# An adaLN block on one core: packed scan columns, two expert pairs spread by TensorE, x over two queues, no filler in the scan

## The diff under test

Tokens are loaded in another order: segment s goes to partition h * 64 + s and column j * 128 of that partition, so that after the transposition column k * 64 + s holds token 8 s + k, and the 64 columns of a step lie side by side. The two partition halves of x are loaded over the queues of SyncE and ScalarE, with one semaphore for each two batches; each output batch is stored in two halves. The filler product of the scan is left out (those ahead of the scan and after it stay). For the first batch the routing weights of pairs 0 and 1 are spread by a TensorE product with a selection matrix and evicted by ScalarE; pairs 2 to 7 get a DMA for each half pair with a semaphore of their own, and groups 2 and 3 follow as before. The preparations for the second batch (z, its transposition, logits, weights) and the zero experts of the first move to later pairs of the first batch, and the residual sum of the second batch now waits on GpSimd until z of the first is made on VectorE.

```diff
-            for k in range(4):
-                sp.dma_start(x_all[:, 2 * k:2 * k + 2, :, :].rearrange("p b j d -> p (b j) d"),
-                             x[2 * k:2 * k + 2].rearrange("b (j p) d -> p (b j) d", p=P)).then_inc(in_x if k else in_x0, 16)
+            for b in range(B):
+                sp.dma_start(x_all[0:HALF, b, :, :], x_halves[b, 0]).then_inc(in_x[b // 2], 16)
...
+            for b in range(2):
+                act.dma_start(x_all[HALF:P, b, :, :], x_halves[b, 1]).then_inc(in_x[0], 16)
...
+                    if n == 0 and g == 0:
+                        for k in range(EARLY, FIRST):
+                            for e2 in range(2):
+                                sp.dma_start(route_w[k // GROUP][e2 * INNER:(e2 + 1) * INNER, k % GROUP, :],
+                                             kept_w[par, 1 + 2 * k + e2:1 + 2 * k + e2 + 1, :]
+                                             .broadcast_to([INNER, 512])).then_inc(in_early[k - EARLY], 16)
...
             pool.wait_ge(res_done, RES_ALL)
             prepare_rstd(0)
+            pool.wait_ge(z_done, 1)
             prepare_x1(1)
...
-                a.activation(H[:, k::SEG_LEN], bank[:, SCAN[n % 2], 0:COLS], ACT.Tanh).then_inc(step_h, 1)
+                a.activation(H4[:, :, k, :], by_group(bank[:, SCAN[n % 2], 0:COLS]), ACT.Tanh).then_inc(step_h, 1)
...
                         prepare_weights(0)
+                        for k in range(EARLY):
+                            act.wait_ge(early_mm, k + 1)
+                            a.activation(route_w[0][:, k, :], bank[:, EARLY_B[k], :], ACT.Identity).then_inc(early_done, 1)
...
+                    if not has_prev and p == 1:
+                        prepare_z(1)
-                    if has_next and p == 1:
+                    if has_next and p == (1 if has_prev else 4):
                         prepare_h2(c + 1, 1 - par)
...
             prepare_exp(0)
-            prepare_z(1)
             experts(0, 0, False, True, True)
...
-                    v.tensor_tensor(h_in[:, :], H[:, k::SEG_LEN], delta[:, k + 1::SEG_LEN], ALU.mult).then_inc(step_in, 1)
+                    v.tensor_tensor(by_group(h_in[:, :]), H4[:, :, k, :], delta4[:, :, k + 1, :], ALU.mult).then_inc(step_in, 1)
...
-                keep_warm(bank[:, SCAN[n % 2], :], 1, 256)
-                seed(dst, slice(k, None, SEG_LEN), False)
+                seed(by_group(dst), drive4[:, :, k, :], False)
                 side(n - 1)
...
                         prepare_weights(0)
+                        pe.wait_ge(weight_t_done, 1)
+                        for k in range(EARLY):
+                            mm(bank[:, EARLY_B[k], :], early_own[:, k, :], weight_t, start=True, stop=True).then_inc(early_mm, 1)
...
-                    if has_next and p == 0:
+                    if has_next and p == (0 if has_prev else 3):
                         prepare_zt(c + 1)
-                    if has_next and p == (3 if has_prev else 4):
+                    if has_next and p == (3 if has_prev else 5):
                         prepare_logits(c + 1, 1 - par)
```

More of the change, by code:

```diff
@@ L86, in adaln_block @@
         zero_bf = sb("zero_bf", [P, P], BF16)
+        early_own = sb("early_own", [E_R + 1, 2, P])
         c_row = sb("c_row", [B, P])
@@ L134, in adaln_block @@
         H = sb("H", [P, GROUPS * T])
+        H4, delta4, drive4 = (t.rearrange("p (g k s) -> p g k s", g=GROUPS, k=SEG_LEN)
+                              for t in (H[:, :], delta, drive))
         h_in = sb("h_in", [P, COLS])
@@ L163, in adaln_block @@
         LEAD = 2
+        EARLY = 2
+        FIRST = 2 * GROUP
+        EARLY_B = (PREP_B, DOWN_B)
         LAG = 3 + LEAD
@@ L199, in adaln_block @@
         in_small = sem("in_small")
-        in_x0 = sem("in_x0")
-        in_x = sem("in_x")
+        in_x = [sem(f"in_x{k}") for k in range(B // 2)]
         in_affine = sem("in_affine")
@@ L263, in adaln_block @@
         in_route = [sem(f"in_route{g}") for g in range(PAIRS // 4)]
+        in_early = [sem(f"in_early{k}") for k in range(FIRST - EARLY)]
+        early_mm = sem("early_mm")
+        early_done = sem("early_done")
         silu_done = sem("silu_done")
@@ L294, in adaln_block @@
         out_dma = sem("out_dma")
-        out_tiles = out.rearrange("b (j p) d -> b p j d", p=P)
+        HALF = P // 2
+        x_halves = x.rearrange("b (s j h) d -> b h s j d", j=NT, h=2)
+        out_halves = out.rearrange("b (s j h) d -> b h s j d", j=NT, h=2)
         gu_view = gate_up[0:E_R].rearrange("(pair e2) (gu i) h -> e2 gu i pair h", e2=2, gu=2)
@@ L299, in adaln_block @@
         N_SETUP_CONST = 11
+        N_X = 4
         LOW, GONE = -3.0e38, 3.0e38
@@ L308, in wait_apart, with by_group, by_step @@
         def wait_apart(eng, s, value):
-            if not isinstance(value, int):
-                eng.wait_ge(in_x, 16 * 3)
             eng.wait_ge(s, value)
+        def by_group(t):
+            return t.rearrange("p (g s) -> p g s", g=GROUPS)
+        def by_step(t):
+            return t.rearrange("p (g o s) -> p g o s", g=GROUPS, o=1)
         def row(k, b):
@@ L372, in leave @@
                 sp.wait_ge(out_ready, c + 1)
-                sp.dma_start(out_tiles[bass.ds(c, 1)].rearrange("a p j d -> p (a j) d"), out_sb[:, :, :]).then_inc(out_dma, 16)
+                for h in range(2):
+                    sp.dma_start(out_halves[c, h], out_sb[h * HALF:(h + 1) * HALF, :, :]).then_inc(out_dma, 16)
             def spread_weights(n, par):
@@ L381, in spread_weights @@
                     wait(sp, act_done, (n - 1) * PAIRS + GROUP * (g + 1))
-                    for e2 in range(2):
+                    if n == 0 and g == 0:
[4 more added lines that the diff above has]
+                                             .broadcast_to([INNER, 512])).then_inc(in_early[k - EARLY], 16)
+                    for e2 in range(2 if n or g >= FIRST // GROUP else 0):
                         one = kept_w[par, 1 + GROUP * 2 * g:1 + GROUP * 2 * (g + 1), :].rearrange("(k e2) n -> e2 k n", e2=2)[e2]
@@ L385, in spread_weights @@
                                      one.unsqueeze(0).broadcast_to([INNER, GROUP, 512])).then_inc(in_route[g], 16)
-                    if g == 0:
+                    if g == (0 if n else 2):
                         wait(sp, zero_done, n)
@@ L398, in _ @@
             leave(B - 1)
-            sp.wait_ge(out_dma, 16 * B)
+            sp.wait_ge(out_dma, 32 * B)
         @block.gpsimd
@@ L430, in _ @@
             assert made[0] == N_SETUP_CONST + 2
+            for k in range(EARLY):
+                const(g.tensor_copy(early_own[:, k, :].rearrange("p (e n) -> p e n", e=2),
+                                    ident[0:E_R + 1, 1 + 2 * k:1 + 2 * k + 2].unsqueeze(2).broadcast_to([E_R + 1, 2, INNER])))
             def rstd(norm, par, b, before, shape, powed, done, used):
@@ L514, in experts @@
             def experts(c, par, has_next, has_two):
+                late = c == 0
                 for p in range(PAIRS):
@@ L521, in experts @@
                                         ALU.subtract).then_inc(lo_done, 1)
-                    if has_next and p == 2:
+                    if has_next and p == (5 if late else 2):
                         prepare_lo(c + 1, 1 - par)
-                    if has_two and p == 5:
+                    if has_two and p == (7 if late else 5):
                         prepare_x1(c + 2)
@@ L551, in _ @@
             a.activation(warm[:, 1:2], minus_half[:, 0:1], ACT.Sigmoid)
+            for b in range(2, B):
+                act.dma_start(x_all[HALF:P, b, :, :], x_halves[b, 1]).then_inc(in_x[b // 2], 16)
             def take_rows(k):
@@ L637, in _ @@
                         act.wait_ge(more_mm, s * SEG_LEN + k + 1)
-                        a.activation(H[:, bass.ds(k, COLS, SEG_LEN)], bank[:, SCAN[0], 0:COLS], ACT.Tanh).then_inc(more_h, 1)
+                        a.activation(H4[:, :, bass.ds(k, 1), :], by_step(bank[:, SCAN[0], 0:COLS]), ACT.Tanh).then_inc(more_h, 1)
             def prepare_z(n):
@@ L680, in experts @@
                         prepare_weights(0)
+                        for k in range(EARLY):
+                            act.wait_ge(early_mm, k + 1)
+                            a.activation(route_w[0][:, k, :], bank[:, EARLY_B[k], :], ACT.Identity).then_inc(early_done, 1)
                     if p >= LEAD or has_prev:
                         high_part(q - LEAD, (p - LEAD) % 4)
-                    if has_next and p == 1:
+                    if not has_prev and p == 1:
+                        prepare_z(1)
+                    if has_next and p == (1 if has_prev else 4):
                         prepare_h2(c + 1, 1 - par)
-                    if has_next and p == 5:
+                    if has_next and p == (5 if has_prev else 6):
                         prepare_exp(c + 1)
-                    if has_next and p == 11:
+                    if has_next and p == (11 if has_prev else 12):
                         prepare_weights(c + 1)
@@ L738, in _ @@
```

(62 more changed lines are left out.)

2 lines of the change are left out of this document (removed).

## The computation

```python
h = layernorm(x) * (1 + ca) + sa
xn = layernorm(h) * gamma + beta
delta = sigmoid(xn @ w_delta + b_delta)        # 512 x 16 per batch
drive = xn @ w_in + b_in
gate = sigmoid(xn @ w_gate + b_gate)
s[t] = tanh((s[t-1] * delta[t]) @ A + drive[t])  # over 512 tokens
x = x + ga * (h + (s @ C) * gate)
h = layernorm(x) * (1 + cb) + sb
score = softmax(h @ classifier.T)              # 32 experts and 8 zero experts
w = 2.5 * score at the top 6 of score + bias, else 0
f = sum over 32 experts of w[e] * ((silu(h @ Wg[e].T) * (h @ Wu[e].T)) @ Wd[e].T)
out = x + gb * (f + h * sum of w over the zero experts)
```

## Where the time went without the edit

| What | Value |
|---|---|
| Median time, three runs (416.3 to 418.32) | 416.33 us |
| Profiled execution, its own time | 420.09 us |
| Profiled execution, span | 418.1 us |
| TensorE, VectorE, ScalarE, GpSimd busy | 92%, 68%, 59%, 60% |
| TensorE busy and granted clock, 100 to 110 us | 6.86 us, 1.00 |
| TensorE busy and granted clock, 110 to 120 us | 1.13 us, 0.63 |
| TensorE busy and granted clock, 120 to 130 us | 10.00 us, 0.69 |
| TensorE busy and granted clock, 130 to 140 us | 10.00 us, 1.00 |
| TensorE busy and granted clock, 30 to 40 us | 5.68 us, 1.00 |

### Profiler output for the unedited kernel

The page is one execution under the profiler, slowest core; times in us unless marked ns, Lnnn a source line. Parts: engine busy times, 40 slices in busy tenths (PEclk is TensorE's granted clock), DMA queues, the critical chain, the costliest instruction groups (busy, mean ns, idle before and its releaser), DMA issues.

```text
span 418.1 us, 6265 instructions
## 1 busy us (share of the span) xinstructions
PE 384.7 (92%) x1817; PEld 295.8 (71%) x1817; DVE 285.7 (68%) x767; ACT 247.7 (59%) x464; POOL 248.9 (60%) x283
## 2 busy tenths in 40 slices
PE   8366999997369999999999999999999999999995
PEld 6332587665258788788778787877878787788883
DVE  4998366256057865976696678669766956967663
ACT  4799464436146576576657557665657576565551
POOL 5588655442055755685677658557756765566662
PEclk9869899999859999999999999999999999999999
DMA  8790000000496298069419914960792299169400
GB/s 238 126 192 1 0 0 2 2 0 2 104 194 136 55 220 160 27 141 213 81 34 199 211 31 105 216 127 26 163 213 60 71 177 206 33 153 210 97 2 25
DMA packets 33738, 44.47 MB, mean 106 GB/s; under 512 B 2397, under 2 KB 15904, under 8 KB 33704
## 3 DMA queue, kind: packets, MB, share of 16 engines
q1 hardware_dynamic: 33688, 44.07, 50.7%
q10 hardware_dynamic: 16, 0.00, 0.0%
HBM read 41.43 MB, written 2.64 MB: 105 GB/s over the span
## 4 chain that ended last, share of the span: by engine, by line
PE 82%; DVE 3%; ACT 3%; DMA 3%; POOL 2%; issue 1%; POOLq 0%; SPq 0%; DVEq 0%; ACTq 0%
PE bank L1309 22%; PE bank L1311 21%; PE bank L1310 21%; PE bank L1209 3%; PE bank L1230 2%; DMA x_all<-kept_w 2%; PE bank L1305 2%; PE bank L1246 2%; PE bank L1293 2%; PE bank L1204 2%; PE bank L1224 1%; ACT xn_all L571 1%; PE bank L1328 1%; PE bank L1184 1%; DVE stats L727 1%
## 5 line engine op out<-in xcount | busy, mean ns | idle before, releaser
L520 POOL TENSOR_TENSOR act_lo<-gu_raw,act_hi 128x512 fp32r<-128x512 f32 x127 | 165.1, 1305 | 118.3 <-ACT act_hi L671 112.0
L1032 DVE TENSOR_TENSOR bank<-gu_raw,bank 128x512 f32<-128x512 f32 x128 | 88.5, 692 | 75.9 <-PE bank L1311 38.5
L1309 PE MATMUL bank<-h_hi,w_hi 128*128 128x512 f32 x256 | 105.7, 413 | 10.8 <-DVE gu_raw L1040 10.7
L671 ACT ACTIVATE act_hi<-gu_raw 128x512 fp32r<-128x512 f32 x128 | 80.2, 627 | 57.5 <-DVE gu_raw L1040 55.7
L678 ACT ACTIVATE gu_raw<-bank 128x512 f32<-128x512 f32 x128 | 75.7, 592 | 62.3 <-PE bank L1311 62.2
L1311 PE MATMUL bank<-h_hi,w_lo 128*128 128x512 f32 x256 | 102.1, 399 | 0.0
L1310 PE MATMUL bank<-h_lo,w_hi 128*128 128x512 f32 x256 | 102.0, 398 | 0.0
L1309 PEld LDWEIGHTS bank<-h_hi,w_hi 128*128 128x128 f32 x256 | 48.7, 190 | 23.8 <-DVE gu_raw L1040 11.2
L1311 PEld LDWEIGHTS bank<-h_hi,w_lo 128*128 128x128 f32 x256 | 48.6, 190 | 11.7
L1310 PEld LDWEIGHTS bank<-h_lo,w_hi 128*128 128x128 f32 x256 | 48.7, 190 | 10.1
L1309 PE MATMUL bank<-act_hi,w_hi 128*128 128x512 f32 x128 | 51.4, 402 | 0.6 <-POOL act_lo L520 0.6
(11 more groups left out here) (161 smaller groups left out, 526.0 us busy)
## 6 DMA issues: line engine op xcount, KB each, us to landing
x_all<-kept_w SPq DMA_DIRECT2D x16, 512.0 KB, 6.4
rows_room<-kept_w SPq DMA_DIRECT2D x16, 512.0 KB, 10.8
scan_in<-kept_w SPq DMA_DIRECT2D x16, 512.0 KB, 14.9
route_own<-kept_w SPq DMA_DIRECT2D x16, 512.0 KB, 14.0
x_all<-in_L_attn_x_dram SPq DMA_DIRECT2D x4, 512.0 KB, 7.0
gu_raw<-_L_ffn_gate_up_proj_dram SPq DMA_DIRECT2D x4, 512.0 KB, 9.3
rows_room<-kept_w SPq DMA_DIRECT2D x8, 256.0 KB, 8.3
out_dram<-dn_raw SPq DMA_DIRECT2D x8, 256.0 KB, 2.3
```

What stands on the lines that cost most here:

```text
L520: g.tensor_tensor(act_lo[:, p % 4, :], act4[:, p % 4, :], act_hi[:, p % 4, :].bitcast(F32), ALU.subtract).then_inc(lo_done, 1)
L671: a.activation(act_hi[:, slot, :], act4[:, slot, :], ACT.Identity).then_inc(hi_done, 1)
L1032: v.tensor_tensor(bank[:, UP_B[p % 4], :], silu_g[:, p % 2, :], bank[:, UP_B[p % 4], :], ALU.mult).then_inc(gated_done, 1)
L1309: mm(dst, w_hi[:, which, pair, :], hi, start=first, stop=False)
```

## Timing with the edit

New time over old: 0.9672, so faster.

| Kernel | Median | Ratio to before, 95% interval |
|---|---|---|
| before, beside the changed kernel | 416.60 us | |
| changed | 403.36 us | 0.9672 (0.9638 to 0.9707) |

The change takes 13.2 us off; 17.5 us were forecast. The profiled execution of the changed kernel took 402.94 us, with a span of 401.1 us.

The account below looks back on a forecast made before the run. The prediction took the scan and the first batch to lie on the path to the end, because the experts behind them keep TensorE full. Sum: 416.3 - 4 - 13 - 0.5 = 398.8 us, range 394.5 to 404.5 us.

Parts of the forecast that it names:

- The scan: Scan of 23 steps: twelve shorter by 0.13 us and eleven by 0.24 us, about 4 us in all.
- the ring of product, tanh and multiplication: Scan step with weight side work: 1.41 us with three hand-overs; packing the multiplication, 0.40 to 0.28 us, gives about 1.28 us.
- Gate steps: Scan steps with gate side work, bound by TensorE's order: 1.64 us, about 1.40 us without filler and with packed seed.
- the strongest danger: In the scan without filler: clock falls to 1.2 GHz, TensorE work takes twice as long, end about 427 us; slower 0.03.
- The first batch: First batch's wait for spread routing weights: first weigh at about 105.5 instead of 118.12 us, about 13 us with clock.
- about 10 us: First batch: of TensorE's 10.7 us idle, what comes back after doing the second batch's preparation later.
- 3.5 us of clock: First batch: cost of the granted clock of 0.63 to 0.69 up to 130 us after TensorE's idle time.
- The loads of x: Start of the kernel: loading x over two queues and waiting for less of it gives perhaps 0.5 us.

## Looking back

### Why the prediction was right in direction and range, and named a drop 4.3 us too large

The prediction named 398.8 us with a range of 394.5 to 404.5 us; the kernel takes 403.36 us (416.60 before). The range held it, near its upper end. **The main cause of the gain**: about 8 us come from the first batch, where TensorE no longer waits some 8.5 us for the spread of the routing weights and no longer works at half clock for some 8 us after that, and over 5 us come from scan steps that are shorter because their columns lie side by side. With the first batch as before and all else changed the kernel took 411.79 us (416.90 before); with the old column order and all else changed it took 409.28 us. A second trace of the kernel before, 416.92 us long and so near its median, closes the sum: the changed one has 6.4 us less up to the scan's last reduction, 8.2 us less from there to the first store, and 0.8 us more behind it, 13.8 us of span in all.

**The scan, said to bring 4 us: right in mechanism, a little too small.** The prediction said that the ring of product, tanh and multiplication sets a weight step and that packing shortens it to 1.28 us. It went from 1.41 to 1.18 us (1.19 in the step shown). The multiplication was sized rightly (0.28 us estimated, 0.29 measured), but the tanh, which the prediction left at 0.40 us, fell to 0.28 us as well: with the old column order put back alone it took 0.40 us again, so ScalarE also pays for writing columns that lie 32 bytes apart. Gate steps were put at 1.40 us and take 1.30 us, down from 1.64 us. The scan ended 6.5 to 6.6 us earlier in the traces. With the first batch as before the median shows 5.1 us of it; the traces show 0.7 us of the rest lost ahead of the first store, for no reason that they show, and 0.8 us at the end of the kernel.

**The filler, named as part of the gate steps' gain and, left out, as the strongest danger: a small gain, no danger.** With the filler put back into the packed scan the kernel took 403.25 us. Weight steps stayed at 1.18 us and gate steps grew by 0.11 us, 1.0 us over the scan, which the medians don't show. The granted clock was 1.00 through the whole scan without filler, as the prediction argued from a stretch with 5.68 us of TensorE work in 10 us that kept its clock. (The time it gave for the other case, 427 us, is about 429 us by its own terms, 398.8 and 23 steps of 1.3 us.)

**The first batch, said to bring 13 us: right in mechanism, mis-sized; this is the step that failed.** It brought 8.1 to 8.4 us (411.79 - 403.36, or 13.2 - 5.1 by the distances to the kernel before). The first weigh did come as much sooner as said: 12.9 us, counted from the scan's last reduction (32.7 us behind it in the first trace of before, 19.8 us as changed), where 12.6 us were forecast. What failed is that nearly all of it, about 10 us, was to come back to TensorE beside 3.5 us of clock. The traces show three reasons.

- The sum was made from one profiled execution of before that took 420.09 us while the median is 416.6 us. A second trace of the same kernel, 416.92 us long, has 8.23 us of idle TensorE where the first had 10.7 us, and its first batch is 2.9 us shorter from one write of weights to the next (31.90 against 34.81 us). The prediction took the long wait as the typical one. Against the first trace the stretch from the scan's last reduction to the first store is 11.1 us shorter, against the second 8.2 us.
- The spread by TensorE isn't free. Its two products hold TensorE for 2.0 us (its busy time, from 96.75 us), after a wait of 0.7 us for the weights' eviction. The prediction counted them in the time of the first weigh, but not against the 10 us that were to come back.
- New waits appeared. These are TensorE's waits of the changed kernel from the scan's end to the first store, each with its total, count and longest:

```profile
PE bank L1348 <- DVE gu_raw L1049: 1.1, 1, 1.1
PE bank L1348 <- DVE gu_raw L1076: 1.0, 2, 0.6
PE bank L1387 <- ACT wmod_sb L698: 0.7, 1, 0.7
```

TensorE now waits for VectorE for 2.1 us. The 1.1 us stand in the second batch. Its weights are written at 127.47 us, and its first weigh waits for its DMA up to 137.91 us, a wait that VectorE did not have in the second batch of before. The timeline of the changed kernel:

```profile
137.91 0.69 DVE L1076 TENSOR_TENSOR gu_raw<-bank,x_all 128x512 f32<-128x512 f32 x1 [2.65 <-DMA x_all<-kept_w]
...
143.91 0.74 DVE L1049 SCALAR_TENSOR_TENSOR gu_raw<-bank,now_gb,dn_raw 128x512 f32<-128x512 f32 x1
...
144.71 0.50 PE L1348 MATMUL bank<-act_hi,w_hi 128*128 128x512 f32 x1 [1.14 <-DVE gu_raw L1049]
```

VectorE is busy for 6.60 of the 6.80 us from there to 144.71 us, and TensorE's next product into the bank of the down sums waits for it. The account closes to within about half a microsecond. Against the kernel with the first batch as before, 8.5 us of waiting for the spread, 1.7 us of waiting for the second batch's z and an estimated 4 us of half clock are gone (half of 8 us), and 2.0 + 0.7 + 2.1 us are new: 14.2 - 4.8 = 9.4 us. The stretch from the scan's last reduction to the first store is 86.41 - 77.48 = 8.9 us shorter, and the median 8.4 us. The half is borne out by the three traces with that first batch: with about 6.5, 7.4 and 7.9 us at half clock the time from TensorE's restart to the next write of weights was 22.05, 22.46 and 22.69 us.

That the clock holds in the first batch is not sure either. With the filler put back into the scan, and the first batch as changed, TensorE worked at half clock from about 99.9 to 103.3 us though it had waited for 0.7 us at most; the stretch from the scan's last reduction to the first store was no longer for it (77.42 against 77.48 us), as TensorE was busy for 1.2 us more of it and idle for 1.2 us less. So TensorE alone no longer sets the pace there.

**What within the first batch does it.** With pairs 0 and 1 by small DMAs instead of TensorE the kernel took 405.63 us, its first weigh 5.4 us after the write of the weights (9.4 us with the large DMAs, 1.9 us as changed). With the second batch's z, transposition and h2 put back ahead of the first weigh it took 404.54 us. Both ran on another chip, where the kernel before took 417.64 us, so that they lie 12.0 and 13.1 us below it, against 13.2 us. The first is an indication and the second shows nothing: the intervals overlap with that of the change (0.9749, 0.9685 to 0.9813, and 0.9692, 0.9658 to 0.9727, beside 0.9672, 0.9638 to 0.9707). How the 8 us divide between the spread by TensorE, the small DMAs and the moved preparation stays open.

**The loads of x, said to bring 0.5 us: nothing.** The first statistics of x start at 7.50 us instead of 5.89 us, and the last of the scan's inputs is written from 47.82 us on instead of 47.84 us. In the stage between VectorE and ScalarE have the least room (9.76 and 10.00 us busy in the 10 us from 20 us on). The loads were not undone alone, and the inputs came between 47.50 and 49.06 us in the traces that share these loads, so half a microsecond either way would not show.

**The stores in two halves, which the sum left out: 0.8 us lost.** The last store of before, then that of the changed kernel:

```profile
415.36 0.39 SPq L373 DMA_DIRECT2D out_dram<-dn_raw  x1
...
397.64 1.19 SPq L390 DMA_DIRECT2D out_dram<-dn_raw  x2
```

The halves are issued one behind the other, and the kernel ends 3.5 us after the start of the issue (span 401.1 us) instead of 2.7 us (418.1 us). Every trace with stores in halves has this longer end; the stores were not undone alone.

### What to carry to other kernels

A serial chain of small instructions is worth repacking, because more than one engine in the ring can pay for scattered columns: here reading and writing them side by side took 0.10 to 0.12 us off each of two links, in each of the scan's steps. Before a wait is counted as gain, look at a second execution for how long it mostly is, then subtract what the work that replaces it costs on the engine that was waiting, and ask where the next batch will wait. A filler beside a serial chain may be nearly free and useless at once, and only leaving it out shows that.

### What the runs showed that was not expected

- ScalarE wrote 128 columns in 402 ns with 32 bytes between them and in 277 ns side by side (medians of 24 instructions each); VectorE's product went from 393 to 293 ns, and TensorE's seed from 0.62 to 0.39 us. The Trainium skill (Vector Engine (DVE) Microarchitecture Reference, section "Measured stream behaviour on trn2") gives for VectorE about 1.04 ns per column for packed streams and about 2.5 ns for sources that step by 24 words at each element. The trace agrees in direction for VectorE, but its difference is 0.8 ns per column (100 ns over 128), with steps of 8 words.
- TensorE's clock fell to half behind a wait of 3.25 us (pairs 0 and 1 by DMA), but also behind waits of 0.7 us at most (filler put back into the scan), while the changed kernel, with waits of up to 1.14 us behind the scan, showed 1.00 from 100 to 130 us. The wait alone doesn't tell these apart. The Trainium skill (TensorE: Matmul & The Clock Gate, section "What's actually happening") says that the gate passes the half or the full rate and nothing between; the stretches after the waits agree, with 0.50 and then 1.00, and what lies between only where a stretch holds the switch.
- The wait for the same DMAs in the same kernel before differed by 2.5 us between two executions (10.71 and 8.23 us of idle TensorE).
